# Perceiver layer with experts: return rows from a scan beside the routing table, a second gather that waits per chunk, and GpSimd adding the first slot

## What was changed

VectorE's block of ranks, weights and return rows is moved ahead of `x_lo(0, 0)`, right behind the routing table. Its ranking by a compare of every pair of experts (two passes over 128x256 for each of four chunks) becomes one scan over 16 x 8 elements of a partition. A matmul that gave the totals of the last chunk now gives those of every chunk, and VectorE works out from them how many tiles must be stored before each chunk of slot 1 can be gathered. GpSimd waits for that many ahead of each chunk, not for all 23. The addition of slot 0 goes from VectorE to GpSimd, between the two gathers, as a multiply in place and an add of 128x1024. SyncE waits for all tile stores before it stores the output.

```diff
@@ -810,7 +810,8 @@
                         ins = te.matmul(out, ones16, before[:, r * CT + i], start=False, stop=True)
                     ins.then_inc(count_ps, 1)
                     if r == NC - 1:
-                        te.matmul(PS[:, 5, 0:NE], ones16, before[:, NT], start=True, stop=True).then_inc(total_ps, 1)
+                        te.matmul(PS[:, 5, 0:NC * NE].rearrange("p (c e) -> p c e", e=NE), ones16, before[:, CT:NT + 1:CT], start=True, stop=True
+                                  ).then_inc(total_ps, 1)
 
                 if cm:
                     for f in range(6):
@@ -858,6 +859,11 @@
         hid16 = place("hid16", at["gel"], [2, FC, 2, RT], F16)
         zeros = place("zeros", at["hid16"], [D])
         both = place("both", at["zeros"], [2, NT, NE])
+        group = place("group", at["x16"], [NT, NE])
+        order = place("order", at["group"], [NT, NE])
+        cover = place("cover", at["order"], [NC, TPE])
+        until = place("until", at["cover"], [NC + 1])
+        until_par = place("until_par", at["until"], [NC + 1, 2])
         assert at["both"] <= at["WV2"], "over RWKV's weights"
         b1s = place("b1s", A0, [NE, FC])
         tiles_of_e = place("tiles_of_e", at["b1s"], [NE])
@@ -870,8 +876,8 @@
         first_f = place("first_f", at["used"], [NTILE])
         table = place("table", at["first_f"], [3, NTILE], I32)
         pad_at = place("pad_at", at["table"], [NE], I32)
-        early_f = place("early_f", at["pad_at"], [NTILE + 1])
-        early = place("early", at["early_f"], [2], I32)
+        early_f = place("early_f", at["pad_at"], [NC + 1, NTILE + 1])
+        early = place("early", at["early_f"], [NC + 1, 2], I32)
         weight = place("weight", at["early"], [2, NT])
         back_f = place("back_f", at["weight"], [2, NT])
         back_u = place("back_u", at["back_f"], [2, NT], U32)
...
@@ -950,6 +956,8 @@
             for j in range(NTILE - 3, NTILE):
                 step(j, j // 2, j % 2)
             store(NTILE - 1, (NTILE - 1) % 2)
+            for par in range(2):
+                sp.wait_ge(y_sent[par], 16 * ((NTILE + 1 - par) // 2))
             for c in range(NC):
                 sp.wait_ge(added, c + 1)
                 sp.dma_start(out.rearrange("(t p) d -> p t d", p=P)[:, CT * c:CT * (c + 1)], x_all[:, CT * c:CT * (c + 1)]).then_inc(stored, 16)
@@ -965,19 +973,34 @@
 
             pool.wait_ge(back_ready, 1)
 
-            def gather(n):
-                for c in range(NC):
-                    for t in range(CT * c, CT * (c + 1)):
-                        g.indirect_dma_start(gathered[:, n, t], None, returned, bass.IndirectOffsetOnAxis(ap=back_u[:, n, t:t + 1], axis=0)
-                                             ).then_inc(gather_in[n][c], 16)
-
-            for par in range(2):
-                stores = pool.value_load(early[0:1, par:par + 1], min_val=16, max_val=16 * NTILE)
-                wait_apart(pool, y_sent[par], stores)
-            gather(0)
-            for par in range(2):
-                pool.wait_ge(y_sent[par], 16 * ((NTILE + 1 - par) // 2))
-            gather(1)
+            def gather(n, c):
+                for t in range(CT * c, CT * (c + 1)):
+                    g.indirect_dma_start(gathered[:, n, t], None, returned, bass.IndirectOffsetOnAxis(ap=back_u[:, n, t:t + 1], axis=0)
+                                         ).then_inc(gather_in[n][c], 16)
+
+            def tiles_stored(which):
+
+                for par in range(2):
+                    stores = pool.value_load(early[0:1, which, par:par + 1], min_val=16, max_val=16 * NTILE)
+                    wait_apart(pool, y_sent[par], stores)
+
+            def combine(n, c):
+
+                tiles = slice(CT * c, CT * (c + 1))
+                pool.wait_ge(gather_in[n][c], CT * 16)
+                for t in range(CT * c, CT * (c + 1)):
+                    k = own.mark(g.tensor_scalar(gathered[:, n, t], gathered[:, n, t], weight[:, n, t:t + 1], 0.0, ALU.mult, ALU.add))
+                pool.wait_ge(pool_step, k)
+                g.tensor_tensor(x_all[:, tiles], x_all[:, tiles], gathered[:, n, tiles], ALU.add).then_inc(first_added, 1)
+
+            tiles_stored(0)
+            for c in range(NC):
+                gather(0, c)
+            for c in range(NC):
+                combine(0, c)
+            for c in range(NC):
+                tiles_stored(c + 1)
+                gather(1, c)
 
         def moe_scalar(act):
             a = nc.scalar
@@ -1021,7 +1044,7 @@
 
             dve.wait_ge(total_ps, 1)
             dve.wait_ge(rows_ready, NC)
-            total = PS[:, 5, 0:NE]
+            total = PS[:, 5, NE * (NC - 1):NE * NC]
             own.mark(v.tensor_tensor(ends, total, rc[:, R_BASE:R_BASE + NE], ALU.add))
             bc8 = [P, NE, TPE]
             own.link(v.tensor_tensor(more, total.unsqueeze(2).to_broadcast(bc8), rc[:, R_TILE:R_TILE + TPE].unsqueeze(1).to_broadcast(bc8), ALU.is_gt))
@@ -1054,6 +1077,36 @@
             own.link(v.tensor_tensor(first_f, first_f, expert_f, ALU.add))
             own.link(v.tensor_tensor(first_f, first_f, used, ALU.mult))
             v.tensor_copy(table[:, 1], first_f).then_inc(table_ready, 1)
+
+
+            flat = lambda t: t.rearrange("p t e -> p (t e)")
+            own.link(v.memset(group, 1.0))
+            own.link(v.memset(group[:, :, 0:1], 0.0))
+            own.link(v.tensor_tensor_scan(flat(order), flat(group), flat(taken), 0.0, ALU.mult, ALU.add))
+            own.link(v.tensor_tensor(order, order, taken, ALU.mult))
+            own.mark(v.scalar_tensor_tensor(both[:, 0], order, 2.0, gate, ALU.is_equal, ALU.mult))
+            own.link(v.scalar_tensor_tensor(both[:, 1], order, 1.0, gate, ALU.is_equal, ALU.mult))
+            own.link(v.tensor_reduce(weight, both, AX.X, ALU.add))
+
+
+            bc_c = [P, NC, TPE]
+            first_of = PS[:, 5, 0:NE * NC].rearrange("p (c e) -> p c e", e=NE)[:, :, 0:1].to_broadcast(bc_c)
+            own.mark(v.memset(until[:, 0:1], 0.0))
+            own.mark(v.memset(early_f, 0.0))
+            own.link(v.tensor_tensor(cover, first_of, rc[:, R_TILE:R_TILE + TPE].unsqueeze(1).to_broadcast(bc_c), ALU.is_gt))
+            own.link(v.tensor_reduce(until[:, 1:], cover, AX.X, ALU.add))
+            own.link(v.tensor_scalar(until, until, starts[:, 0:1], None, ALU.add))
+            bc_j = [P, NC + 1, NTILE]
+            own.link(v.tensor_tensor(early_f[:, :, 0:NTILE], j_f.unsqueeze(1).to_broadcast(bc_j), until.unsqueeze(2).to_broadcast(bc_j), ALU.is_lt))
+            own.link(v.tensor_reduce(until_par, early_f.rearrange("p c (i n) -> p c n i", n=2), AX.X, ALU.add))
+            own.mark(v.tensor_scalar(early, until_par, 16.0, 0.0, ALU.mult, ALU.add))
+
+            own.link(v.scalar_tensor_tensor(starts, starts, float(RT), rc[:, R_BASE:R_BASE + NE], ALU.mult, ALU.subtract))
+            own.link(v.tensor_tensor(row_of, row_of, starts.unsqueeze(1).to_broadcast([P, NT, NE]), ALU.add))
+            own.mark(v.scalar_tensor_tensor(both[:, 0], order, 2.0, row_of, ALU.is_equal, ALU.mult))
+            own.link(v.scalar_tensor_tensor(both[:, 1], order, 1.0, row_of, ALU.is_equal, ALU.mult))
+            own.link(v.tensor_reduce(back_f, both, AX.X, ALU.add))
+            v.tensor_copy(back_u, back_f).then_inc(back_ready, 1)
 
             def x_lo(j, par):
                 dve.wait_ge(x_hi_out, j + 1)
@@ -1079,43 +1132,14 @@
                     y(j - 1, i + (par - 1), 1 - par)
 
             x_lo(0, 0)
-
-            full = [P, CT, NE, NE]
-            takers = both.rearrange("p n t e -> p (n t e)").rearrange("p (t e j) -> p t e j", e=NE, j=NE)
-            for c in range(NC):
-                tiles = slice(CT * c, CT * (c + 1))
-                own.link(v.tensor_tensor(takers, taken[:, tiles].unsqueeze(2).to_broadcast(full), later.unsqueeze(1).to_broadcast(full), ALU.mult))
-                own.link(v.tensor_reduce(rank[:, tiles], takers, AX.X, ALU.add))
-            own.link(v.scalar_tensor_tensor(rank, taken, -8.0, rank, ALU.mult, ALU.add))
-
-            full = [P, NT, NE]
-            own.mark(v.scalar_tensor_tensor(both[:, 0], rank, -8.0, gate, ALU.is_equal, ALU.mult))
-            own.link(v.scalar_tensor_tensor(both[:, 1], rank, -7.0, gate, ALU.is_equal, ALU.mult))
-            own.link(v.tensor_reduce(weight, both, AX.X, ALU.add))
-
-            own.mark(v.memset(early_f[:, NTILE:], 0.0))
-            own.link(v.tensor_scalar(early_f[:, 0:NTILE], j_f, starts[:, 0:1], 16.0, ALU.is_lt, ALU.mult))
-            own.link(v.tensor_reduce(back_f[:, 0, 0:2], early_f.rearrange("p (i n) -> p n i", n=2), AX.X, ALU.add))
-            own.link(v.tensor_copy(early, back_f[:, 0, 0:2]))
-            own.link(v.scalar_tensor_tensor(starts, starts, float(RT), rc[:, R_BASE:R_BASE + NE], ALU.mult, ALU.subtract))
-            own.link(v.tensor_tensor(row_of, row_of, starts.unsqueeze(1).to_broadcast(full), ALU.add))
```

(25 more changed lines are left out.)

## The program it belongs to

```python
def _L0_ffn_ref(x, w_gate, W1, b1, W2, b2):          # x: 64 x 32 tokens of 256; 8 experts, top 2, hidden 1024
    flat_x = x.reshape(-1, D)
    gate = jax.nn.softmax(flat_x @ w_gate.T, axis=-1)
    topk_scores, topk_idx = jax.lax.top_k(gate, TOP_K)
    cw = (jax.nn.one_hot(topk_idx, N_EXPERTS) * topk_scores[..., None]).sum(axis=1)
    h = jax.nn.gelu(jnp.einsum('td,edh->teh', flat_x, W1) + b1, approximate=False)
    y = jnp.einsum('teh,ehd->ted', h, W2) + b2
    return jnp.einsum('ted,te->td', y, cw).reshape(B, S, D)
x = x + _L0_ffn_ref(_layernorm(x), ...)
```

## Baseline

| | us |
|---|---|
| median of three runs | 1222.14 |
| the profiled execution, device time | 1223.24 |
| its span | 1221.3 |
| busy PE / DVE / ACT / POOL | 951.2 / 731.5 / 555.3 / 696.9 |
| PE busy in 900:920 / 920:940 / 940:960 (of 20.0 each) | 2.60 / 15.22 / 18.84 |
| granted clock in these | 0.63 / 0.77 / 1.00 |
| PE busy in 1100:1150 (of 50.0) | 47.98 |
| POOL busy in 1050:1100 | 0.00 |
| PE busy in 1200:1221 (of 21.0) | 0.00 |

### One profiled run, no edit

One profiled execution on the slowest core, in us unless ns is written; L12 is line 12 of the kernel. 1 busy time (PEld: TensorE's weight loads), 2 busy tenths in 40 slices (PEclk: granted clock), 3 DMA queues, 4 the chain that ended last, 5 costly groups with the idle time before them and its releaser, 6 DMA issues.

```text
span 1221.3 us, 27530 instructions
## 1 busy us (share of the span) xinstructions
PE 951.2 (78%) x9101; PEld 717.3 (59%) x9102; DVE 731.5 (60%) x1461; ACT 555.3 (45%) x1186; POOL 696.9 (57%) x1005
## 2 busy tenths in 40 slices
PE   4755999999999999957769787564136999999980
PEld 3443777777777777733436454433025888888870
DVE  5433777777777777756495777632578564333333
ACT  0322666666666666632353635251023455454430
POOL 8399666656666666722162544748689996000605
PEclk9877999999999999978788988877567999999995
DMA  7000111111111112600000002001443443121414
GB/s 278 0 19 18 36 43 35 43 34 42 35 43 34 43 34 61 181 1 0 1 1 1 1 1 69 35 1 69 151 135 125 158 157 99 43 64 55 121 44 137
DMA packets 61194, 74.79 MB, mean 61 GB/s; under 512 B 4192, under 2 KB 54496, under 8 KB 60896
## 3 DMA queue, kind: packets, MB, share of 16 engines
q1 hardware_dynamic: 53728, 49.07, 13.2%
q0 software_dynamic: 7424, 25.17, 6.3%
HBM read 53.78 MB, written 20.45 MB: 61 GB/s over the span
## 4 chain that ended last, share of the span: by engine, by line
PE 61%; POOL 14%; DVE 11%; ACT 6%; issue 6%; DMA 1%; SPq 1%; DVEq 0%; POOLq 0%; ACTq 0%
PE PS L729 11%; PE PS L1144 10%; PE PS L1160 10%; PE PS L1612 6%; PE PS L1641 6%; PE PS L1629 5%; PE PS L1602 5%; PE PS L1656 4%; POOL arena L298 3%; POOL arena L971 1%; POOL routed L345 1%; PE PS L1660 1%; DVE arena L1529 1%; PE PS L1570 1%; ACT arena L1414 1%
## 5 line engine op out<-in xcount | busy, mean ns | idle before, releaser
L729 PE MATMUL PS<-arena 128*128 128x256 f16 (+2 forms) x1248 | 206.4, 331 | 50.7 <-POOL arena L298 41.3
L729 PEld LDWEIGHTS PS<-arena 128*128 128x128 f16 x1248 | 124.1, 106 | 131.0 <-POOL arena L298 43.7
L1414 ACT ACTIVATE arena<-PS 128x640 f16<-128x640 f32 x128 | 90.0, 703 | 184.9 <-PE PS L1660 184.9
L1510 DVE SCALAR_TENSOR_TENSOR arena<-PS,arena 128x640 f16<-128x640 f32 x128 | 105.4, 824 | 74.8 <-ACT arena L1414 74.8
L1160 PE MATMUL PS<-arena 128*128 128x256 f16 x1104 | 128.3, 278 | 22.9 <-DVE arena L1060 22.9
L1077 DVE TENSOR_TENSOR arena<-arena 128x1024 f16<-128x1024 f32 x46 | 84.8, 1854 | 101.6 <-ACT arena L1003 101.6
L1144 PE MATMUL PS<-arena 128*128 x1104 | 124.6, 273 | 10.8 <-issue 10.8
L298 POOL TENSOR_TENSOR arena<-arena 128x512 f16<-128x512 f32 (+1 forms) x64 | 78.3, 1238 | 94.3 <-ACT arena L548 31.5
L1160 PEld LDWEIGHTS PS<-arena 128*128 x1104 | 108.1, 100 | 39.8 <-issue 25.1
L1144 PEld LDWEIGHTS PS<-arena 128*128 128x128 f16 x1104 | 105.9, 98 | 29.4 <-issue 16.6
L971 POOL DMA_INDIRECT arena<-returned,arena x32 | 37.1, 1160 | 149.5 <-issue 112.2
(11 more groups left out here) (221 smaller groups left out, 1768.8 us busy)
## 6 DMA issues: line engine op xcount, KB each, us to landing
arena<-in_ctx_t SPq DMA_DIRECT2D x64, 257.0 KB, 2.8
arena<-in_w POOLq DMA_DIRECT2D x16, 1024.0 KB, 6.1
returned<-arena SPq DMA_DIRECT2D x1, 5888.0 KB, 23.6
arena<-routed SPq DMA_DIRECT2D x23, 256.0 KB, 2.7
returned<-arena SPq DMA_DIRECT2D x23, 256.0 KB, 2.2
arena<-in_b SPq DMA_DIRECT2D x23, 128.0 KB, 2.9
arena<-in_w_all SPq DMA_DIRECT2D x1, 2312.0 KB, 12.7
arena<-in_x SPq DMA_DIRECT2D x4, 512.0 KB, 7.3
```

The source lines that it names most:

```text
L729: ins = te.matmul(out, lhs(a), rhs(b), start=n == 0, stop=n == last)
L1414: s.activation(PT[:, HI], PS[:, 6:8].rearrange("p a n -> p (a n)")[:, 0:5 * P], ACT.Copy, scale=P_SCALE).then_inc(pt_hi, 1)
L1510: v.scalar_tensor_tensor(PT[:, LO], PS[:, 6:8].rearrange("p a n -> p (a n)")[:, 0:5 * P], P_SCALE, PT[:, HI], ALU.mult, ALU.subtract).then ...
```

## Timing with the edit

The kernel now needs 3.2% less time.

The kernel after takes 1184.12 us (median of four, 1182.91 to 1185.47) against 1222.68 us before, run alongside (median of four, the three of 1222.14 us and one more): a ratio of 0.9677, 95% interval 0.9659 to 0.9694, so 38.6 us or 3.2% less. The profiled execution took 1184.5 us, its span is 1182.7 us, 38.6 us shorter than the 1221.3 us of before.

The account below looks back on a forecast made before the run. Two waits bound the kernel: TensorE's 22.18 us before the second expert tile and the 31 us tail. Removing about 22 and 18 us gave a span near 1180 us; predicted 1181 us, range 1174 to 1192.

Parts of the forecast that it names:

- The block hides ahead of the first `x_lo`: Ahead of the first x_lo: the moved block, estimated 5 to 7 us, fits into 13.59 us in which VectorE waited anyway.
- The tile phase moves 22 us earlier: From the second expert tile on: TensorE's 22.18 us idle goes, whole tile phase about 22 us earlier, last y near 1165.5.
- The waits per chunk stop mattering, and GpSimd's queue sets the end: Tail: expert 0 needs probably two or three of the last six tiles, so GpSimd's own queue sets the end.
- The size of that chain: GpSimd's tail: first gather from 1107.5 about 23 us, additions 17, second gather 25, landing near 1175; span near 1180.
- TensorE's and VectorE's path ends just below GpSimd's: Tail: last y 1166, sixteen additions of 0.42 us and a store end near 1177, just below GpSimd's 1180.
- 18 of the tail's 31 us go: From the second gather's old start at 1190.61 to the end: about 18 of 31 us go.
- The way to end slower: Gap held otherwise, such as weight splits; expert 0's rows reach every chunk's last tile; tail +1 us a chunk: 1226 us; slower 0.02.

## Afterwards

### Why the prediction was right

The main cause of the 38.6 us is twofold. About 21 to 23 us come from VectorE's block of ranks and return rows, which was moved from a stretch that it shared with GpSimd's weight splits into an idle one: with that move alone the kernel took 1201.07 us, 22.9 us under the 1223.95 us of before. About 15 to 17 us come from the second gather, which no longer waits for tiles that it needs no row from: with that wait restored the kernel took 1198.90 us for 1184.12, 14.8 us more, and the kernel with the move alone (1201.07 us) took 16.9 us more than one that has the move, the scan and the waits per chunk and leaves both additions to VectorE (1184.13 us).

- **The block hides ahead of the first `x_lo`.** Right: 5.3 us in the trace, with 8.27 us of idle time left. The forecast took an estimated 5 to 7 us, without a row that it came from.
- **The tile phase moves 22 us earlier.** Right: 22.1 us from the first `x_lo` to the second tile, and 21.14 us for the last `y`, as the traces stand; the part ahead of the block ran 1.9 us later in this execution, and the remaining tiles needed 1.0 us less (904.65 to 1166.35, for 924.78 to 1187.49 before).
- **Why it was long before** was not in the forecast, which took its 29 us as given and hid the block because it was now some twenty small instructions. The runs show that in the new place the shorter ranking was not needed: with the old ranking there the kernel took 1184.92 us. In the old place it helps in part. With the new, short block there the second tile still waited 14.39 us, for 22.18 with the old ranking, and the kernel took 1196.76 us (1193.81 to 1201.06), since the block's instructions were held behind GpSimd's; with GpSimd held back during it, 1185.32 us.
- **The waits per chunk stop mattering, and GpSimd's queue sets the end.** Right: the second gather follows the last addition by 0.15 us, and VectorE waits 5.00 us for the last chunk's rows. The chain that ended last names the store of a tile as what released the gather's first call at 1153.35, but that store landed (1153.37) within 0.2 us of the end of the additions (1153.20); with the additions taken off GpSimd the second gather had begun by 1133.6 us, 20 us earlier, and had no wait between its chunks either.
- **The size of that chain** was off by 4 us in each of two terms, which cancel by chance, and the median came within 3 us of the forecast by that luck. The additions on GpSimd were estimated at 17 us and took 21.0 us (1132.19 to 1153.20): four of 128x1024 took 2.35 us each, for 2.2 forecast from a mean over two shapes, and sixteen multiplies of 128x256, given about 8 us, took 11.3, 0.71 us each. The quickest four took 0.46 us each with VectorE idle, and the slower ones stood beside VectorE's low parts, one of which took 3.15 us in place of 1.23. That these two hold each other up is read from the times; no run separates them. The second gather with its register loads was given 25 us and took 21.05 us: the gap between its calls is 0.30 us at a chunk's border too, so the loads and waits that are met cost nothing that shows. In all the span was forecast near 1180 us and was 1182.7, of which 1.1 us is the first gather's start, 1108.56 for 1107.5. The median was forecast at 1181 us and measured at 1184.12.
- **TensorE's and VectorE's path ends just below GpSimd's.** Not tested as such. By an estimate from the trace after it would have ended near 1177, as forecast: the last `y`'s end near 1167, sixteen additions of 0.41 us, and 3.3 us from the last addition to the end, 6 us below the 1182.7 measured. Sixteen more additions on VectorE bring it level: with all of them there and GpSimd done 17.8 us earlier, the kernel took 1184.13 us, the same.
- **18 of the tail's 31 us go.** The trace has 17.45 us of 33.8 from the last `y` on. About 14.5 of these are the wait (30.85 against 16.35 us of tail with and without it) and 3.0 us that VectorE no longer adds slot 0 while GpSimd issues the gather. So the additions on GpSimd are worth those 3.0 us where the gather waits for all tiles (two kernels that differ in the ranking too); with the waits per chunk they are worth nothing that shows (1184.12 us with them, 1184.13 without, each interval some 2 us to either side).

The way to end slower that the forecast named, a gap held by something else and chunk waits that reach the last tile, did not come about. The gap was in fact bound up with the weight splits, as that rival had it, but through their instructions beside VectorE's and not through weights that came late.

### What to carry to other kernels

When many small VectorE instructions take 2 to 4 us each, look at what GpSimd executes at the same time before making them fewer: moving them 14 us earlier, into a stretch where GpSimd only issues DMAs, was worth 22 us. Making them fewer took 7.8 us off TensorE's wait in the old place, and nothing more once they had been moved. A gather should wait for the rows it reads and not for the loop to end, above all where the loop runs over padding tiles. And before work is moved from one engine to another at the end of a kernel, add up both queues to the end: here the last addition ended at 1179.35 with the work split and at 1180.96 with all of it on VectorE, so the move was free and worthless.

### What the runs showed of the hardware

- With the short block beside the weight splits, VectorE instructions on SBUF with two tensor inputs, and TENSOR_SCALAR and CAST too, were held, and each held one ended within 0.2 us of the end of a GpSimd instruction of 128x2048: a TENSOR_SCALAR of 128x5 took 0.23 us beside a waiting GpSimd and 2.95 us beside its TENSOR_TENSOR. In the trace of before the four TENSOR_TENSOR of 128x256 (0.60 us alone) ended 0.47 us behind GpSimd's instruction. TENSOR_REDUCE and an instruction with one input in PSUM were not held. The Trainium skill, "SBUF — State Buffer", section "Who interferes with whom", has the same division: it counts `cast` and `tensor_scalar` among those that can take the shared pair, and says that `tensor_reduce` never contends on trn2. This case's trace agrees (0.42 us for 128x256 inside GpSimd's 4.19 us).
- GpSimd's gather calls stretch as well: 0.95 us as a rule, 2.01 and 1.85 us beside VectorE's TENSOR_TENSOR of 128x1024 (1.23 us), and 3.26 us for the second call of the last gather beside its SCALAR_TENSOR_TENSOR additions (before, and with only the block moved), where with VectorE idle that call took 0.98 us. Not every call beside those additions is slow: the one just ahead of it took 1.15 us, and three beside the eight additions in the kernel after took 0.95 to 1.28 us. That this is the same sharing is argued from the times, not tried by itself.
- TensorE's granted clock came back with its work. In 900 to 920 us it was 0.63 before, where TensorE was busy for 2.60 us, and 0.97 after, busy for 19.36 us. The 48 matmuls of the second tile took 7.60 us behind the long wait (granted clock 0.70) and 5.40 us without it (1.00; the same instructions). That is 113 ns for each, as in the stretches with a granted clock of 1.00, the level of 2.4 GHz. Of these 2.2 us only 1.0 is seen in the length of the tile phase from there on.
